# Mixture of experts on one core: expert second layer feature-major, gates spread by a product, gate work one group early

## What was changed

The expert second layer is made feature-major, two experts to a product: `ew2` is padded with zeros to 128 columns, so that expert 2q fills partitions 0 to 63 and expert 2q+1 partitions 64 to 127, and bias and relu come with the eviction by ScalarE. The gates are brought to that layout by a product of the transposed gates with a constant 0/1 matrix (`spread`), into the PSUM of `px`, and VectorE multiplies the two. The one-row bias products and the transposes of the expert results are gone. Logits, gates and gate transposes of group g+1 are computed during group g (group 0 ahead of the loop), rows are normalized two groups ahead, `ring` has three banks, and the gates have one of their own (`pg`). The output layer goes by pairs of tiles.

```diff
-FFN_RING = 9
+MOE_RING = 9
+
+
+def over_groups_by_two(eng, body):
+
+    loops = GROUPS // 2 - 1
+    with eng.Fori(0, loops) as gg:
+        for h in range(2):
+            body(gg * 2 + h, h)
+    for g in range(2 * loops, GROUPS):
+        body(g, g % 2)
 
 
 def mixture(nc, K, a):
-
-
-
 
     NE, EH1, EH2, SH1, SH2 = 4, 128, 64, 256, 128
     PAIRS = NE * EH2 // P
+    R, L1 = MOE_RING, 2 + 4
+    BANKS = 3
...
+        ew1, ew2 = ph.sb("ew1", [P, NE, 2, EH1]), ph.sb("ew2", [P, NE, P])
         ew3 = ph.sb("ew3", [P, PAIRS, D])
         gw, gb = ph.sb("gw", [P, 2, NE]), ph.sb("gb", [P, NE])
         sb1, sb2 = ph.sb("sb1", [P, 2]), ph.sb("sb2", [P, 1])
-        eb1 = ph.sb("eb1", [P, NE])
-        eb2 = ph.sb("eb2", [1, NE * EH2])
+        eb1, eb2 = ph.sb("eb1", [P, NE]), ph.sb("eb2", [P, PAIRS])
...
+        spread = ph.sb("spread", [NE + 1, PAIRS, P])
...
+        e2 = ph.sb("e2", [P, PAIRS, GW * P])
...
-        pe2 = ph.ps("pe2", [P, GW, PAIRS * P])
+        ring = [ph.ps(f"ring{i}", [P, GW * P]) for i in range(BANKS)]
+        pg = ph.ps("pg", [P, GW * P])
...
+            sp.wait_ge(zeroed, 1)
+            for e in range(NE):
+                put(ew2[:, e, e % 2 * EH2:(e % 2 + 1) * EH2], a["L0_ffn_eW2"][e, :, :])
...
+            def rows_turned(g, h):
+                pe.wait_ge(normed, g + 1)
+                turn_rows(nc, K, xn[h], px, turned)
+
+            def logits(g, h):
+                pe.wait_ge(xt_kept, g + 1)
                 for i in range(GW):
                     for k in range(2):
-                        ins = mm(at(0)[:, i * NE:(i + 1) * NE], xt[h][:, k, i * P:(i + 1) * P], gw[:, k, :],
+                        ins = mm(pg[:, i * NE:(i + 1) * NE], xt[h][:, k, i * P:(i + 1) * P], gw[:, k, :],
                                  start=(k == 0), stop=(k == 1))
-                ins.then_inc(S["ring_done"], 1)
-                for m in range(2 + NE):
-                    if m == 0:
-                        pe.wait_ge(S["g5t_kept"], g + 1)
-                    elif m == 1:
-                        pe.wait_ge(S["lg_kept"], g + 1)
-                    else:
-                        pe.wait_ge(S["h1_kept"], g * (2 + NE) + m - 1)
+                ins.then_inc(lg_done, 1)
+
+            def gates_turned(g):
+                pe.wait_ge(weighed, g + 1)
+                for i in range(GW):
+                    ins = nc.tensor.transpose(pg[0:NE + 1, i * P:(i + 1) * P], g5[:, i, :], K.ident[:, :])
+                ins.then_inc(g5_done, 1)
+
+            pe.wait_ge(loaded, 16 * LOADS)
+            rows_turned(0, 0)
+            logits(0, 0)
+            gates_turned(0)
+            pe.wait_ge(spread_set, 1)
+
+            def body(g, h):
+                at = lambda i: ring[(R * h + i) % BANKS]
+
+                def first(m):
+                    pe.wait_ge(ring_kept, g * R + m + 1)
                     for k in range(2):
                         wt = sw1[:, k, m * P:(m + 1) * P] if m < 2 else ew1[:, m - 2, k, :]
-                        ins = mm(at(1 + m)[:, :], wt, xt[h][:, k, :], start=(k == 0), stop=(k == 1))
-                    ins.then_inc(S["ring_done"], 1)
+                        ins = mm(at(m)[:, :], wt, xt[h][:, k, :], start=(k == 0), stop=(k == 1))
+                    ins.then_inc(ring_done, 1)
+
                 if not last(g):
-                    pe.wait_ge(S["normed"], g + 2)
-                    pe.wait_ge(S["e2t_kept"], g + 1)
-                    turn_rows(nc, K, xn[1 - h], px, S["turned"])
-                pe.wait_ge(S["h1_kept"], g * (2 + NE) + 5)
+                    pe.wait_ge(e2t_kept, g * PAIRS + 1)
+                    rows_turned(g + 1, 1 - h)
+                pe.wait_ge(xt_kept, g + 1)
+                for m in range(3):
+                    first(m)
+                if not last(g):
+                    pe.wait_ge(g5t_kept, g + 1)
+                    logits(g + 1, 1 - h)
+                for m in range(3, L1):
+                    first(m)
+                pe.wait_ge(ring_kept, g * R + L1 + 1)
                 for k in range(2):
-                    ins = mm(at(7)[:, :], sw2[:, k, :], h1[:, k, :], start=(k == 0), stop=(k == 1))
-                ins.then_inc(S["ring_done"], 1)
-                pe.wait_ge(S["h1_kept"], (g + 1) * (2 + NE))
-                pe.wait_ge(S["e2_ready"], g + 1)
-                for i in range(GW):
-                    mm(pe2[:, i, :], K.ones[0:1, :], eb2[0:1, :], start=True, stop=False)
-                    for e in range(NE):
-                        ins = mm(pe2[:, i, e * EH2:(e + 1) * EH2], h1[:, 2 + e, i * P:(i + 1) * P], ew2[:, e, :],
-                                 start=False, stop=(e == NE - 1))
-                ins.then_inc(S["e2_done"], 1)
-                pe.wait_ge(S["weighed"], g + 1)
-                for i in range(GW):
-                    ins = nc.tensor.transpose(at(8)[0:NE + 1, i * P:(i + 1) * P], g5[:, i, :], K.ident[:, :])
-                ins.then_inc(S["ring_done"], 1)
-                pe.wait_ge(S["e2_ready"], g + 2)
+                    ins = mm(at(L1)[:, :], sw2[:, k, :], h1[:, k, :], start=(k == 0), stop=(k == 1))
+                ins.then_inc(ring_done, 1)
+                pe.wait_ge(g5t_kept, g + 1)
+                for q in range(PAIRS):
+                    mm(px[:, q, :], spread[:, q, :], g5t[:, :], start=True, stop=True).then_inc(gb_done, 1)
+                for q in range(PAIRS):
+                    pe.wait_ge(ring_kept, g * R + max(L1 + 1 + q, BANKS + 2 + 2 * q + 1) + 1)
+                    for j in range(2):
+                        ins = mm(at(L1 + 1 + q)[:, :], ew2[:, 2 * q + j, :], h1[:, 2 + 2 * q + j, :], start=(j == 0),
+                                 stop=(j == 1))
+                    ins.then_inc(ring_done, 1)
+                pe.wait_ge(ring_kept, g * R + BANKS + L1 + 1)
+                pe.wait_ge(added, g + 1)
+                for pair in ((0, 2), (1, 3)):
+                    for i in pair:
+                        c = slice(i * P, (i + 1) * P)
+                        mm(po[:, i, :], h2[:, c], sw3[:, :], start=True, stop=False)
+                        mm(po[:, i, :], g5t[:, c], b3[:, :], start=False, stop=False)
+                    for q in range(PAIRS):
+                        pe.wait_ge(e2t_kept, g * PAIRS + q + 2)
+                        for i in pair:
+                            ins = mm(po[:, i, :], e2t[:, q, i * P:(i + 1) * P], ew3[:, q, :], start=False,
+                                     stop=(q == PAIRS - 1))
+                ins.then_inc(out_done, 1)
                 if not last(g):
-                    pe.wait_ge(S["xt_kept"], g + 2)
-                for i in range(GW):
-                    for q in range(PAIRS):
-                        ins = nc.tensor.transpose(px[:, q, i * P:(i + 1) * P], e2[:, i, q * P:(q + 1) * P],
-                                                  K.ident[:, :])
-                ins.then_inc(S["e2_turned"], 1)
-                pe.wait_ge(S["h2_kept"], g + 2)
-                pe.wait_ge(S["added"], g + 1)
-                pe.wait_ge(S["g5t_kept"], g + 2)
-                pe.wait_ge(S["e2t_kept"], g + 2)
-                for i in range(GW):
-                    c = slice(i * P, (i + 1) * P)
-                    mm(po[:, i, :], h2[:, c], sw3[:, :], start=True, stop=False)
-                    mm(po[:, i, :], g5t[:, c], b3[:, :], start=False, stop=False)
-                    for q in range(PAIRS):
-                        ins = mm(po[:, i, :], e2t[:, q, c], ew3[:, q, :], start=False, stop=(q == PAIRS - 1))
-                ins.then_inc(S["out_done"], 1)
-            over_groups(pe, body)
+                    pe.wait_ge(lg_kept, g + 2)
+                    gates_turned(g + 1)
+            over_groups_by_two(pe, body)
...
+            act.sem_inc(ring_kept, BANKS)
+            act.wait_ge(loaded, 16 * LOADS)
+            for g in range(2):
+                for i in range(GW):
+                    normal_row(g, g, i)
+            act.wait_ge(lg_done, 1)
+            act.activation(lg[:, :, :], pg[:, 0:GW * NE].rearrange("p (w e) -> p w e", e=NE), ACT.Copy
+                           ).then_inc(lg_kept, 1)
+            exponentials(0)
+            exponentials_of_two(0)
+            gates_kept(0)
+
+            def body(g, h):
+                at = lambda i: ring[(R * h + i) % BANKS]
+
+                def rect(i, out, bias):
+                    act.wait_ge(ring_done, g * R + i + 1)
+                    act.activation(out, at(i)[:, :], ACT.Relu, bias=bias).then_inc(ring_kept, 1)
+
+                if not far(g):
+                    act.wait_ge(turned, g + 1)
+                for m in range(L1):
+                    rect(m, h1[:, m, :], sb1[:, m:m + 1] if m < 2 else eb1[:, m - 2:m - 1])
+                    if 1 <= m <= GW and not far(g):
+                        normal_row(g + 2, h, m - 1)
+                    if m == 3 and not last(g):
+                        logits_kept(g + 1)
                 if not last(g):
-                    act.wait_ge(S["turned"], g + 1)
```

(168 more changed lines are left out.)

5 lines of the change are left out of this document (removed).

## The program it belongs to

```python
def _shared_mlp(x, W1, b1, W2, b2, W3, b3):          # 256 -> 256 -> 128 -> 256
    h = relu(x @ W1 + b1); h = relu(h @ W2 + b2); return h @ W3 + b3
def _experts_mlp(x, eW1, eb1, eW2, eb2, eW3, eb3):   # 4 experts, 256 -> 128 -> 64 -> 256
    h = relu(einsum('baf,efh->ebah', x, eW1) + eb1[:, None, None, :])
    h = relu(einsum('ebah,ehg->ebag', h, eW2) + eb2[:, None, None, :])
    return moveaxis(einsum('ebag,ego->ebao', h, eW3) + eb3[:, None, None, :], 0, -1)
gates = softmax(x @ gW + gb); topv, topi = top_k(gates, 2); topw = softmax(topv)
x = x + shared + sum(experts[topi] * topw)           # x inside the layer is the layernorm of x
```

## The kernel as it stood

| | before |
|---|---|
| median of 3 runs | 13320.02 us (13317.64 to 13325.31) |
| profiled execution | 13307.44 us, span 13305.7 us |
| mixture: first row transposes to last output product | 6771.8 to about 7862 us of the span |
| one group, mean | 43.92 us |
| TensorE busy, 6808 to 7862 us | 1013.45 of 1054 us, granted clock 0.73 of full |
| VectorE busy, same stretch | 203.07 us |
| ScalarE busy, same stretch | 224.04 us |
| VectorE's longest wait there: for the output layer, L943 | 440.4 us in 25 times |

### Profiler output for the unedited kernel

How to read it: one execution, slowest core, us unless ns; L and a number is a source line. 1 busy time by engine, 2 the same in 40 slices (tenths; PEclk the granted TensorE clock), 3 DMA queues, 4 the chain that set the end, 5 groups by cost and what they waited for, 6 DMA issues and landing times. The chain is left out here.

```text
span 13305.7 us, 123125 instructions
## 1 busy us (share of the span) xinstructions
PE 6014.8 (45%) x23840; PEld 4406.5 (33%) x23841; DVE 4994.4 (38%) x16052; ACT 1604.5 (12%) x3209; POOL 5024.6 (38%) x5307
## 2 busy tenths in 40 slices
PE   5633333233423223232489984333443433442599
PEld 4522222222322222222345553222222222221366
DVE  7623333333322222222322112555555555557311
ACT  0100000000000000000122222111111111111322
POOL 0055555555365555555200001444444444441000
PEclk5555555555555555555567766666666666665799
DMA  1111111111000000000000011222222222221000
GB/s 32 39 27 21 21 21 20 20 21 21 18 11 10 10 10 10 10 10 10 5 5 0 0 54 61 78 78 80 78 79 80 76 81 79 76 84 59 19 16 16
DMA packets 352917, 480.72 MB, mean 36 GB/s; under 512 B 147816, under 2 KB 253262, under 8 KB 352750
## 3 DMA queue, kind: packets, MB, share of 16 engines
q0 software_dynamic: 198016, 334.70, 10.5%
q1 hardware_dynamic: 154734, 144.44, 3.6%
HBM read 429.61 MB, written 49.16 MB: 36 GB/s over the span
## 5 line engine op out<-in xcount | busy, mean ns | idle before, releaser
L554 POOL DMA_INDIRECT conv_rows<-table,conv_idx x3520 | 3330.2, 946 | 3075.5 <-ACT conv_idx L544 2059.1
L628 PE MATMUL conv_pm<-conv_rows,conv_sel 128*128 128x64 f32 (+1 forms) x7040 | 1712.6, 416 | 3975.1 <-DVE conv_sel L600 2973.6
L1291 POOL DMA_INDIRECT att_rows<-ft_rows,att_idx x1760 | 1677.5, 953 | 3931.3 <-ACT att_idx L1305 3410.1
L628 PEld LDWEIGHTS conv_pm<-conv_rows,conv_sel 128*128 128x128 f32 x7040 | 1568.4, 327 | 4119.2 <-DVE conv_sel L600 2864.0
L616 DVE TENSOR_TENSOR acc<-acc,conv_pm 128x64 f32 (+1 forms) x3520 | 714.0, 203 | 2806.0 <-issue 2285.7
L600 DVE TENSOR_SCALAR conv_sel<-iota,edges,edge_w 128x128 f32<-128x128 f32 x3528 | 1037.0, 356 | 1193.0 <-issue 1159.8
L1449 PE MATMUL att_pm<-att_rows,att_sel 128*128 128x264 f32 x3520 | 1281.0, 518 | 122.5 <-DVE att_sel L1510 86.2
L1449 PEld LDWEIGHTS att_pm<-att_rows,att_sel 128*128 128x128 f32 x3520 | 836.2, 257 | 452.4 <-issue 206.6
L1608 DVE TENSOR_TENSOR sums<-sums,att_pm 128x264 f32 x1760 | 751.9, 427 | 204.3 <-PE att_pm L1449 143.1
L544 ACT ACTIVATE conv_idx<-edges 128x8 int32 x440 | 91.6, 209 | 5539.7 <-PE conv_pm L628 2992.4
L1440 PE MATMUL att_pcf<-att_pe_row,att_sel 1*128 1x8 f32 x220 | 64.3, 363 | 1496.9 <-DVEq L1547 1358.6
(11 more groups left out here) (304 smaller groups left out, 6735.3 us busy)
## 6 DMA issues: line engine op xcount, KB each, us to landing
conv_rows<-table,conv_idx POOLq DMA_INDIRECT x3520
att_bc<-places SPq DMA_DIRECT2D x110, 512.0 KB
att_rows<-ft_rows,att_idx POOLq DMA_INDIRECT x1760
ft_rows<-proj_ft SPq DMA_DIRECT2D x25, 544.0 KB
x_spilled<-x_rows SPq DMA_DIRECT2D x1, 12800.0 KB
elu_xg<-x_spilled SPq DMA_DIRECT2D x25, 512.0 KB
x_rows<-x SPq DMA_DIRECT2D x6, 2048.0 KB
out<-ffn_y SPq DMA_DIRECT2D x24, 512.0 KB
```

Of the source, the lines that this page charges most:

```text
L554: pool.indirect_dma_start(out=dest(k), out_offset=None, in_=table, in_offset=bass.IndirectOffsetOnAxis(ap=idx[:, k:k + 1], axis=0)).then_i ...
L628: ins = nc.tensor.matmul(pm[q % RING][:, i, :], sel[:, (q % RING) * QUAD + i, :], rows[:, k, :], start=True, stop=True)
L1291: pool.indirect_dma_start(out=rows[:, k, :], out_offset=None, in_=K.ftd, in_offset=bass.IndirectOffsetOnAxis(ap=idx[:, k:k + 1], axis=0)). ...
```

## A guess before measuring

The tensor engine sets the mixture's time through work, waits and clock; a group falls from 44 to 28.9 us, 15 us in each of 24 groups, 360 us, less about 8 us taken back: 12968 us, range 12925 to 13070.

## On the chip

New time over old: 0.9721, so faster.

| | before | after |
|---|---|---|
| median | 13330.84 us (8 runs, 13317.64 to 13345.38) | 12958.03 us (8 runs, 12949.15 to 12966.40) |
| ratio | | 0.9721, 95% interval 0.9710 to 0.9731 |
| span of the profiled execution | 13305.7 us | 12964.8 us |
| mixture, first row transposes to last addition | 1090.0 us | 738.7 us |
| one group, mean without the last | 43.07 us | 29.12 us |

The kernel is 2.8% faster. The spans of the two profiled executions differ by 340.9 us: the mixture lost 351.3 us; the stages behind it took 5443.9 us before and 5442.1 after; the mixture starts 12.2 us later, 11.4 of them from the graph stages, whose code did not change. The medians differ by 372.8 us; the other 32 us are scatter between executions, which no trace here places. The group time is the distance from one addition of the output layer to the next.

A forecast was written before the change was run, and what follows sets the result against it.

The forecast's parts named there:

- the new group: One mixture group after the change, at full clock throughout: 13.1 + 5.7 + 8.1 + 2 = 28.9 us.
- the stretch of the second layer: From shared second layer's end to output layer: 11.9 us becomes 5.7 us with spreading products, four 512-column products and gate transposes.
- the output layer: Output layer of a mixture group: 16.2 us at half clock becomes about 8.1 us at full clock.
- logits: Logits in a mixture group: 3.3 us at half clock becomes about 2 us at full clock.
- row transposes, first layers and shared second layer: Head of a mixture group, to the first bias product of the old second layer: about 13.1 us at full clock.
- The work ahead of the loop: First group's logits and gates, moved ahead of the mixture loop, and two more loads take back about 8 us.
- The term for the old group: One mixture group before the change taken as 44 us, so 15 us saved in each of 24 groups, 360 us.
- the narrow second layer: Old expert second layer: clock falls to 0.50 while it runs; output layer (16.2 us) and logits (3.3 us) then run at half.
- Waits: Two waits within the 11.9 us before the output layer; without them and narrow products, full clock was expected throughout.
- The rival: In the mixture, clock counts spreading products, five-row biases, logits, transposes as too little: group 57 us, kernel 13640 us; slower 0.03.
- Gates one group early: Mixture gate chain for the next group has slack behind other work; only its work ahead of the loop counts in the cost.

## Looking back

### Why the prediction was right

**Time.** 12968 us was predicted, 12958.03 measured; the range 12925 to 13070 held it. The terms of the new group held: it was put at 28.9 us and took 29.12; the stretch of the second layer at 5.7 us, measured 5.87; the output layer at 8.1, measured 8.47; logits 2 and 1.70; row transposes, first layers and shared second layer 13.1 and 13.08. The work ahead of the loop was put at 8 us: the first layers start 14.1 us after the first row transposes where it was 6.7, and the transposes start 0.8 us later for the mixture's own part, 8.2 in all. The term for the old group was too high: 44 us against a mean of 43.07, so a group gained 13.95 us and not 15.

That the whole came out within 10 us is in part luck. Between additions 23 groups gained 321 us; the last group gained 21.0 (47.42 to 26.46 us) and the stretch up to the first addition 9.3, where 15 us for one more group less 8 us were reckoned. By the medians the kernel gained 372.8 us, 21 more than the 352 forecast; the forecast started from 13320.02 us, the new measurement from 13330.84.

**Main cause.** The gain is mostly clock: TensorE no longer falls to half its clock in every group. A group of the kernel before would take about 33.7 us at full clock (an estimate from the same kernel with its one-row biases filled to 128 rows, 32.24 us, and the 1.49 us that these biases cost more) and took 43.07; a group after takes 29.12 at full clock and never loses it. Of 13.95 us gained per group, 9.4 us (67%) are the clock, and 4.6 us are work and waits taken away: two waits of TensorE, 0.88 and 1.21 us at full clock, the transposes of expert results (1.1 us) and 1.2 us of second layer. Over 24 groups that is about 225 and 110 us.

**What held the clock down.** The prediction laid the fall to the narrow second layer, its 64-column products, and expected full clock once they and the waits were gone. The outcome is right; the cause that it names is half of one. The old second layer mixed 64-column products with bias products of one row, and it took both to lose the clock inside it. With the bias filled with zeros to 128 rows and the narrow products kept, the clock's cost fell from 9.4 to 2.8 us a group; with the products widened to 256 columns and the one-row bias kept, from 9.4 to 2.4; with both, 2.3. In none of these three kernels does the clock fall inside the second layer, where the kernel before lost it in each of 25 groups. What is left is lost mostly in the first 2.2 us of the output layer, right behind the two waits, and a few times at the logits. In the kernel after, cutting the new layer's products back to 64 columns, behind the five-row spreading products, brought 7.9 us of it back.

**Waits.** The prediction made their going a condition of the full clock, but priced them only as idle time. A wait of 1.50 us put ahead of the new output layer cost 5.0 us a group, 3.5 of them clock. If the old waits cost clock too, as the falls right behind them suggest, taking them away was worth more than their 2.1 us; no run took them out alone.

**The rival.** The way to a slower kernel was that spreading products, five-row biases, logits and transposes keep the clock at half. It did not come about, but the new kernel is not far from it: with gates made in their own group and the spreading products moved directly ahead of the output layer the clock fell in most groups (31.60 us on average), and with their rows filled with zeros in that same place it never did (28.73 us). In the kernel after, 3.5 us of 128-row, 512-column products stand between its spreading products and its five-row biases; gates in their own group in that order kept the clock too (29.12 us).

**Gates one group early.** The prediction counted this as neutral but for work ahead of the loop. With gates computed in their own group, and the spreading products kept ahead of the expert second layer, groups took the same 29.12 us and the mixture 3.0 us less. This half of the change brings nothing by itself.

**Rows or short pauses.** Filling rows changed one thing more. TensorE loses about 0.19 us at each change between products of few and of 128 rows: eight such changes fewer in a group took 1.56 us off it at full clock (37.19 to 35.63 us, 256-column products with and without one-row biases). The profile counts this time as busy. So filled rows also took short pauses away, and no run separates the two. Against pauses alone speaks that with 256-column products all eight changes stayed and the clock held through the second layer in every group.

The Trainium skill, page "TensorE: Matmul & The Clock Gate", Part 1, section "What's actually happening", says that a monitor sets the clock by how busy the engine has been, and its section "HAM oscillation — how this bites in real kernels" lays the falls to waits for DMA between bursts of products, which are longer there (3 to 5 us). The wait of 1.50 us agrees in kind, at less length. With the spreading products directly ahead of the output layer the clock fell though TensorE never waited: it was busy 762.30 of 762.30 us from the first to the last addition, and filling rows without changing the number of products or columns (and with two short pauses fewer) ended the falls.

### What to carry to other kernels

Look at the granted clock beside TensorE's busy time: "busy" was 2.00 of 2.00 us where the clock of the kernel before fell to half (7313 to 7315 us of its span, mean clock 0.68), and the price was paid by the output layer behind it, 16.16 us where the new one takes 8.47 at full clock. Do not let products of few rows (biases by a row of ones, spreads of small matrices) stand beside narrow products, waits or one another; put dense work between them, or fill their rows with zeros, which here cost no time on TensorE. Price a wait of TensorE by what runs behind it, not by its length.

### What had not been expected of the hardware

- Zero rows are cheaper than few rows. Spreading products of 5 rows took 1.90 us by starts (7220.05 to 7221.95), of 128 rows 1.72 (6830.31 to 6832.03). A tile of the old second layer took 1.66 us with a one-row bias and 1.32 with 128 rows. The Trainium skill, page "TensorE: Matmul & The Clock Gate", Part 2, section "LDWEIGHTS (loading the stationary operand)", says that a load's time depends on columns, not rows; the loads agree, 182 ns for the five-row biases and 190 for products of 128 rows. What differs is when a load begins. Between products of 128 rows it begins while the product ahead still runs, 0.43 us before its own product at 6830.31; at a change of the row count it begins with its own product, which starts at 7220.05 (PEld rows are weight loads; five rows in the kernel after, then 128 rows):

```profile
7220.04 0.29 PEld L944 LDWEIGHTS moe_px<-moe_g5t,moe_spread 5*128 5x128 f32 x2 [0.76 <-issue]
```
```profile
6829.88 0.19 PEld L947 LDWEIGHTS moe_px<-moe_g5t,moe_spread 128*128 128x128 f32 x1 [0.24 <-issue]
```

  Three pairs of kernels give the same price, 0.17 to 0.20 us a change: 0.34 us for the two changes of a tile, 1.56 us for the eight of a group with 256-column products, and 0.39 us for the two of the spreading products (groups of 29.12 and 28.73 us, whose order differs a little).
- Rows of zeros counted for the clock: with the spreading products filled with zeros it stayed at 1.00 in every group.
- The falls keep a pattern over groups: 29.8, 30.8, 30.8 and 35.0 us came in turn with the spreading products ahead of the output layer, and with the wait nearly every group took 34.13 us. That the pattern follows the length of the group is a guess that no run tested.
- Left open: how few rows or columns, for how long, it takes. No run here measures that.
